# The opening of a graph layer: order of the loads, a shared normalisation and an early release

### What is the reference?

```python
xn = layernorm(x)                                   # by row, eps 1e-5
msg  = segment_sum(xn[src], dst, 6250)              # 200000 gathered rows
mean = msg / maximum(count(dst), 1)
g = relu(relu(mean @ W_l.T + b_l + xn @ W_r.T) @ W_ln.T + xn)
# linear attention, 8 heads of 32: k, v normalised by head
kv = einsum("hnd,hne->hde", ln(k), ln(v)) / 6250    # over all nodes
m = gelu((q @ kv + xn) @ w1 + b1) @ w2 + b2 + xn
x = x + g + m
x = x + ffn(layernorm(x))     # one shared expert, 8 routed, the best 2 of 8
```

### Which lines change?

Five things in the opening are put differently; nothing after it is touched.

1. SyncE loads the chunks of `x` first and `dst` behind them, then the index lists of the first four groups, then the constants. Before, `dst` came first and the index lists last.
2. In each round ScalarE normalises four of the seven tiles (`BY_ACT` = 4) as `x * rs + nb`, with `nb = -mean * rs` in one new instruction of VectorE; VectorE keeps three. ScalarE stores the chunk when both are done.
3. VectorE runs the rounds first, and the work on `dst` behind them.
4. Within that work the groups' ends (`ext`, for which GpSimd waits) come ahead of the bit masks and row numbers. `ext_s` and `extr_s` lie elsewhere for this.
5. TensorE releases the first groups at its very start and not behind the span tables.

```diff
@@ buffers @@
+BY_ACT = 4
-        ext_s, extr_s = flat[:, 0:2 * NS], flat[:, 2 * NS:4 * NS]
+        ext_s = flat[:, (NG + 2) * U:][:, 0:2 * NS]
+        extr_s = onehot[:, :, :, :].rearrange("p a b c -> p (a b c)")[:, 2 * NS:4 * NS]
+        nb_s = sb("nb_s", [P, XCH])
@@ SyncE @@
-            sp.dma_start(dst32_s, dst).then_inc(S["dstin"], 16)
             for c in range(NT // XCH):
                 if c:
                     sp.wait_ge(S["xin"], 16 * c)
                 sp.dma_start(x_s[:, c * XCH:(c + 1) * XCH, :],
...
+            sp.dma_start(dst32_s, dst).then_inc(S["dstin"], 16)
+            for b in range(RING):
+                load_idx(b, NI - 1)
             for to, of in loads:
                 sp.dma_start(to, of).then_inc(S["wts"], 16)
             sp.wait_ge(S["const"], 3)
             sp.dma_start(out[NP:NP + P // 2, :], zero_s[0:P // 2, :]).then_inc(S["ost"], 16)
             sp.wait_ge(S["xnst"], 16 * (NT // XCH))
-            for b in range(RING):
-                load_idx(b, NI - 1)
             sp.wait_ge(S["span"], 2)
@@ ScalarE, in a round @@
                 act.wait_ge(S["ve"], c + 1)
                 nc.scalar.activation(sd_s[:, 0:XCH], ve_s[:, 0:XCH], ACT.Sqrt).then_inc(S["sd"], 1)
+                act.wait_ge(S["nrm"], c + 1)
+                for j in range(BY_ACT):
+                    xj = x_s[:, ds(c * XCH + j, 1), :].squeeze(1)
+                    i = nc.scalar.activation(xj, xj, ACT.Identity, bias=nb_s[:, j:j + 1], scale=rs_s[:, j:j + 1])
+                i.then_inc(S["xna"], 1)
+                act.wait_ge(S["xna"], c + 1)
                 act.wait_ge(S["xn"], c + 1)
@@ VectorE, in a round @@
                 own.step(V.reciprocal(rs_s[:, 0:XCH], sd_s[:, 0:XCH]))
-                for j in range(XCH):
+                V.scalar_tensor_tensor(out=nb_s[:, :], in0=mv_s[:, :, 0:1].squeeze(2), scalar=-1.0, in1=rs_s[:, 0:XCH],
+                                       op0=ALU.mult, op1=ALU.mult).then_inc(S["nrm"], 1)
+                for j in range(BY_ACT, XCH):
@@ VectorE, behind the rounds (taken away ahead of them, where mask and row numbers stood second) @@
+            dve.wait_ge(S["dstin"], 16)
...
+            own.step(pads_first(dst_s))
+            own.step(V.tensor_reduce(ext_s[:, 0:NS], dst_s[:, 0:NS * U].rearrange("p (g u) -> p g u", u=U), AX, ALU.max))
+            own.step(V.tensor_reduce(ext_s[:, NS:], dst_s[:, 0:NS * U].rearrange("p (g u) -> p g u", u=U), AX, ALU.min))
+            V.tensor_scalar(ext_s[:, NS:], ext_s[:, NS:], -1.0, None, ALU.mult).then_inc(S["ext"], 1)
+            own.step(V.tensor_scalar(dst32_s, dst32_s, P - 1, None, ALU.bitwise_and))
+            own.step(pads_first(row_s))
@@ TensorE @@
+            pe.sem_inc(S["pass_"], RING)
             pe.wait_ge(S["wts"], WTS)
             pe.wait_ge(S["const"], 3)
             pe.wait_ge(S["span"], 2)
-            pe.sem_inc(S["pass_"], RING)
```

More of the change, by code:

```diff
@@ L297, in gps_layer @@
         WIDE, SEVERAL = 2 ** RING, 4 ** RING
-        names = """wts const dstin xin xn xnst aggz ext extr span own_dve
+        names = """wts const dstin xin xn nrm xna xnst aggz ext extr span own_dve
             idx0 idx1 idx2 idx3 oneh pass_ added xoneh xpass
@@ L358, in _ @@
                 load_idx(b, NI - 1)
+            for to, of in loads:
+                sp.dma_start(to, of).then_inc(S["wts"], 16)
+            sp.wait_ge(S["const"], 3)
+            sp.dma_start(out[NP:NP + P // 2, :], zero_s[0:P // 2, :]).then_inc(S["ost"], 16)
+            sp.wait_ge(S["xnst"], 16 * (NT // XCH))
             sp.wait_ge(S["span"], 2)
@@ L779, in _ @@
                 dve.sem_inc(S[n], 1)
[L781 to L791, removed]
             with dve.Fori(0, NT // XCH) as c:
@@ L807, in _, with pads_first @@
                 i.then_inc(S["xn"], 1)
+            dve.wait_ge(S["dstin"], 16)
+            def pads_first(to):
+                V.tensor_copy(to[:, 0:2 * U], dst32_s[:, NG * U:])
+                return V.tensor_copy(to[:, 2 * U:], dst32_s[:, 0:NG * U])
+            own.step(pads_first(dst_s))
[4 more added lines that the diff above has]
+            own.step(pads_first(row_s))
             dve.wait_ge(S["wts"], WTS)
```

### What does the profiler show before the change?

The page is one execution under the profiler, slowest core; times in us unless marked ns, Lnnn a source line. Parts: engine busy times, 40 slices in busy tenths (PEclk is TensorE's granted clock), DMA queues, the critical chain, the costliest instruction groups (busy, mean ns, idle before and its releaser), DMA issues.

```text
span 2686.7 us, 51843 instructions
## 1 busy us (share of the span) xinstructions
PE 2346.5 (87%) x12344; PEld 2023.5 (75%) x12345; DVE 1060.6 (39%) x3479; ACT 801.9 (30%) x1897; POOL 1847.6 (69%) x1790
## 2 busy tenths in 40 slices
PE   0688867778779999999999999999999999988998
PEld 0455556666668888888888888888888888877887
DVE  8545443333344343433434343343434334332221
ACT  1233312222223232323333232323323233223332
POOL 2677767777777777777777777777777777751221
PEclk9899978888889999999999999999999999988999
DMA  8333333343345564655556565555656556545764
GB/s 277 87 105 101 107 108 111 107 115 111 103 152 175 146 181 141 182 160 161 176 146 180 141 181 154 168 175 148 180 142 182 151 171 178 147 146 146 216 178 110
DMA packets 256254, 405.91 MB, mean 151 GB/s; under 512 B 70073, under 2 KB 187001, under 8 KB 255578
## 3 DMA queue, kind: packets, MB, share of 16 engines
q0 software_dynamic: 95360, 232.54, 32.2%
q1 hardware_dynamic: 154218, 164.36, 19.0%
q10 hardware_dynamic: 6384, 6.42, 0.7%
HBM read 362.16 MB, written 41.01 MB: 150 GB/s over the span
## 4 chain that ended last, share of the span: by engine, by line
POOL 31%; PE 30%; issue 20%; DMA 7%; DVE 7%; DVEq 2%; POOLq 1%; ACT 0%; SPq 0%; PEldq 0%
POOL region L521 27%; PE p_agg L1408 11%; DMA out_rows<-wkv_s,stok_s 4%; PE p_h L1743 3%; PE p_h L1620 3%; POOL slot_d L543 3%; PE p_y L1594 3%; PE p_agg L1769 2%; DMA region<-xn_d,idx_s 2%; PE p_y L1631 1%; POOL out_rows L552 1%; DMA late<-slot_d 1%; PE p_h L1588 1%; PE p_y L1769 1%; PE p_a L1620 1%
## 5 line engine op out<-in xcount | busy, mean ns | idle before, releaser
L521 POOL DMA_INDIRECT region<-xn_d,idx_s x1568 | 1562.3, 996 | 542.0 <-issue 466.9
L1408 PE MATMUL p_agg<-region,onehot 128*128 128x258 f32 x3136 | 813.7, 416 | 137.9 <-DMA region<-xn_d,idx_s 123.5
L1408 PEld LDWEIGHTS p_agg<-region,onehot 128*128 128x128 f32 x3136 | 639.9, 208 | 261.7 <-issue 132.3
L870 DVE TENSOR_TENSOR onehot<-row_s,iota_s 128x896 f32<-128x896 f32 (+1 forms) x225 | 246.2, 1094 | 172.2 <-issue 169.1
L1631 PE MATMUL p_y<-region 128*128 128x256 f32 x1248 | 282.3, 379 | 0.0
L876 DVE TENSOR_TENSOR late<-late,p_agg 128x258 f32 x176 | 74.6, 424 | 477.4 <-issue 242.7
L696 ACT ACTIVATE work<-p_h,b1s_s 128x128 f32<-128x128 f32 x392 | 112.0, 368 | 503.4 <-PE p_h L1588 503.4
L1631 PEld LDWEIGHTS p_y<-region 128*128 128x128 f32 x1248 | 236.9, 190 | 32.5
L1620 PE MATMUL p_h<-wkv_s,region 128*128 128x256 f32 x936 | 218.1, 383 | 0.8 <-ACT wkv_s L683 0.8
L1594 PE MATMUL p_y<-w2s_s,work 128*128 128x256 f32 x768 | 199.4, 382 | 14.8 <-DVE wkv_s L1088 14.8
L1620 PEld LDWEIGHTS p_h<-wkv_s,region 128*128 128x128 f32 x936 | 174.8, 190 | 23.3 <-issue 1.0
(11 more groups left out here) (256 smaller groups left out, 2900.0 us busy)
## 6 DMA issues: line engine op xcount, KB each, us to landing
region<-in_w1p SPq DMA_DIRECT2D x55, 1024.0 KB, 6.6
region<-in_w2p SPq DMA_DIRECT2D x55, 1024.0 KB
region<-xn_d,idx_s POOLq DMA_INDIRECT x1568
rows_s<-slot_d SPq DMA_DIRECT2D x39, 258.0 KB
region<-in_x SPq DMA_DIRECT2D x7, 896.0 KB, 5.2
xn_d<-region ACTq DMA_DIRECT2D x7, 896.0 KB, 6.6
rows<-in_x SPq DMA_DIRECT2D x49, 128.0 KB
xnr_s<-xn_d SPq DMA_DIRECT2D x49, 128.0 KB
```

The lines of the kernel that those rows point to most:

```text
L521: pool.indirect_dma_start(out=ring[b][:, u, 0:D], out_offset=None, in_=xn_d, in_offset=IND(ap=idx_s[b][:, u:u + 1], axis=0)).then_inc(s_ro ...
L870: return V.tensor_tensor(out, to, rows, ALU.is_equal)
L1408: m = mm(p_agg[b % 2], onehot[:, b % 2, u, :], ring[b][:, u, :], start=u == 0, stop=u == U - 1)
```

### How long did it take before?

| | us |
|---|---|
| time, median of 3 runs | 2691.06 |
| the three runs | 2684.02 to 2691.8 |
| the profiled execution: its own time | 2688.45 |
| its span, from the first to the last instruction | 2686.7 |
| TensorE busy | 2346.5 (87%) |
| GpSimd busy | 1847.6 (69%) |
| VectorE busy | 1060.6 (39%) |
| ScalarE busy | 801.9 (30%) |

### What was predicted before the run?

GpSimd's gathers were taken to bound the key/value stage; gather 22 leaving at 86 instead of 104.0 us (TensorE's first pass deciding over GpSimd's 56 + 27.4 = 83.4) gave 2688.45 - 18.0 = 2670.5 us, range 2662 to 2682.

### What happened to the run time?

Faster: a run takes 0.61% less time than it did.

The changed kernel takes 2669.0 us, the median of six runs (2666.42 to 2675.94), beside 2685.98 us for six runs of the kernel before (2682.48 to 2691.8). The ratio is 0.9939, with a 95% interval of 0.9924 to 0.9954: 16.4 us less (0.0061 x 2686), between 12.4 and 20.4. The forecast was 18.0 us less. The profiled execution took 2671.28 us, 17.2 less than that of before.

The account below looks back on a forecast made before the run.

Parts of the forecast that it names:

- What bounds the stage: Key/value stage, 104 to 340 us: ends when GpSimd has issued its gathers; gather 22 earlier moves everything behind it.
- TensorE follows: Key/value stage: second group starts only 10.7 us earlier; TensorE catches up from 21.0 us of DMA waits, after 2.3 iterations.
- The rival in which it doesn't follow: Key/value stage: VectorE and ScalarE's chain fills the DMA waits' place, only 10.7 us remain, 2677.8 us; chance 0.10.
- TensorE's side: First group: no wait for rows, full clock, 3.3 us; first pass free at 85.4 us, 87.8 at the slow end.
- GpSimd's side: Opening: first gather leaves at 56 us, 21 gathers take 27.4, so gather 22 could leave at 83.4.
- the rival of slower gathers: First 21 gathers: all at 1.62 + 0.30 us beside VectorE, gather 22 at 96.3, 2680.8 us; chance 0.05.
- the 2.6 us of cover between 83.4 and 86: Gather 22: GpSimd ready at 83.4, TensorE's first pass at 86, so lists, ends and first gather have about 2.5 us slack.
- A first gather after 58.6 would cost one for one: Opening: a first gather later than 58.6 us, forecast at 56, delays gather 22 by as much.
- the rounds become bound by loads: Rounds of statistics: start near 6 us, then paced by serial tile loads; last tiles land near 42, last store leaves 48.4.
- ScalarE's step: Rounds: each of ScalarE's four 128x256 activations takes 0.45 us, its whole turn 5.0 us, level with VectorE.
- the rival of longer rounds: Rounds: 0.81 us a step and a second table load make ScalarE's turn 7.7 us, total 2680 us; chance 0.07.
- the rival in which they come too late: Constants land 18 to 20 us later, no gain, chance 0.07; or near 102 us, total 2706, slower, chance 0.04.

Follow-up runs that it names:

- kernel 11: Changed kernel with 28 constants loaded behind the last store, `agg_s` cleared early by GpSimd and ScalarE, two `x` chunk loads in flight: 2659.37 us, ratio 0.9923.
- kernel 3: Changed kernel without ScalarE's share, VectorE normalising all seven tiles of a round: 2675.55 us, ratio 0.9954.
- 4: Changed kernel with the index lists loaded behind the stores, as before the change: 2679.95 us, ratio 0.9969.
- 7: Changed kernel with 28 of the 34 constants loaded behind the last store, with a semaphore of their own: 2663.97 us, ratio 0.9927.
- 1: Changed kernel with TensorE's first release put back behind the span tables: 2690.61 us, ratio 1.001.
- kernel 5: Changed kernel with the groups' ends put back behind the bit masks and row numbers: 2668.35 us, one run.
- 6: Changed kernel with GpSimd's one memset of `agg_s` cut into 49 small ones: 2671.91 us, ratio 0.9967.
- 10: The changed kernel measured again, unaltered, for comparison on one chip: 2668.3 us, ratio 0.9942.
- 8: Changed kernel with both 49 small memsets and 28 constants loaded behind the last store: 2665.77 us, ratio 0.9941.
- kernel 9: Changed kernel with 28 constants loaded behind the last store and `agg_s` cleared early, shared by GpSimd and ScalarE: 2664.26 us, ratio 0.9934.
- 12: Changed kernel with 28 constants loaded behind the last store, measured once more on another chip comparison: 2666.11 us, ratio 0.9937.
- 2: Kernel before the change with only TensorE's first release moved to its start: 2684.05 us, ratio 0.9983.

### Why was the prediction right, and where its steps were not?

**What bounds the stage: right.** "Whatever makes gather 22 earlier moves everything behind it, as long as TensorE can follow" is the table's last two columns. From -2.7 to about +17 us, the timed gain follows gather 22 nearly one for one (4.8 and 4.6, 9.2 and 8.3, 14.7 and 16.4), with 8.4 and 12.4 as the widest miss, of about the interval's half width. The 9.2 us by which TensorE's second group moved lie outside the changed kernel's interval of 12.4 to 20.4. The length from gather 22 to the stop is 265.3 to 271.0 us in all kernels.

**TensorE follows: right, by the step named.** The 10.7 us forecast for the second group's start were taken between two ends of the first group (95.8 was such an end), and there 10.9 were measured; the second group starts only 9.2 us earlier, for the new wait for VectorE. The rest TensorE makes up by 5.9 us fewer waits for rows. The rival in which it doesn't follow is out: even 26.4 us at gather 22 reach the stop in kernel 11 as 24.8.

**TensorE's side: right here, but the reason given isn't enough.** The first group had no wait for rows, took 3.22 us at full clock (3.3 forecast) and was over at 84.9. The prediction let the slow clock go with the stop in front of the group. Kernels 3, 4 and 7 had no such stop either, and their first groups took 4.22, 5.35 and 4.39 us: at its start each matmul took 0.64 us, at its end 0.38. In the kernel before these are the lengths at a granted clock of 0.50 (90.2 to 94.8 us; 1.2 GHz) and of 1.00 (95 to 102 us; 2.4 GHz). So in these kernels the clock rose only within the group, though TensorE had run its preface up to it without a stop. In the changed kernel it had risen by then, which the prediction hadn't asked. Gather 22 didn't hang on it.

**The size: two terms of GpSimd's side were too small.** Forecast were 56 for the first gather, 27.4 us for the 21 gathers, and so 83.4, under TensorE's 86. Measured were 60.21, 29.1 and 89.32. The first term is the last store's way to HBM: taken at the old median of 6.6 us, it took 11.1 (the old maximum was 11.2). Constants beside it are the reason: the last store took 9.0 to 12.9 us where they were issued around it (changed, 1, 3 to 6, 10) and 4.1 to 5.3 us where 28 of them came behind it (7 to 9, 11, 12). The second is the rival of slower gathers, in part: four of the 21 ran beside VectorE's one-hots and a product and took 1.78, 1.36, 1.78 and 1.38 us instead of 0.95. The casts and tables that the prediction had in mind did nothing of the kind: the ten gathers beside them, from 64.13 to 75.46, took 0.95 or 0.96 us each. Together 4.2 + 1.7 = 5.9 us, less the 2.6 us of cover between 83.4 and 86, are the 3.3 that gather 22 came short. "A first gather after 58.6 would cost one for one" is borne out by kernel 3: 7.0 later at gather 1, 6.3 at gather 22.

**The step that failed: "the rounds become bound by loads".** The last store was issued at 47.99 (48.4 forecast), but not for the reason given. The prediction had the row of the cast that sat 9.30 us behind the memset, and let the stall go with the cast: it had the rounds begin with the first chunk, near 6 us, and took nothing for the memset. It didn't go; it passed to the first instruction of the same kind in VectorE's new order, the `TENSOR_SCALAR` at 9.11 (5.57 us, 0.17 in the other rounds). From 14.71 on the rounds ran at their own 5.03 us (5.0 forecast), and each chunk was there before its round. Kernel 3 shows it (VectorE's work counted in full) and kernel 9 shows the loads as the limit just behind. The last chunk landed at 40.0 (42 forecast), so loads alone would have let the last store go 6.4 us behind that, at 46.4. Two errors, the hold left out and the chunks taken too late, met at nearly the right time by chance.

**Smaller terms.** ScalarE's step took 0.52 us (2.07 / 4; 0.45 taken), with one table load a round, so the rival of longer rounds is out. The constants came 0.66 us later, inside the bounds (1.5 taken); the rival in which they come too late is out. (In that rival's sum, 17.3 MB from 12 us on at 189 GB/s end at 103.5, not near 102; nothing hangs on it.) Of the parts, the release is needed, for without it nothing is left (1), and alone it is worth 4.6 (2). Without early lists 8.3 are left (4). Without ScalarE's share 12.4 are left (3), a difference that the trace shows and the times don't. The order of the ends is worth nothing (5). The rounds ahead of the work on `dst` weren't taken out by themselves.

**Open.** With gather 22 18 to 26 us earlier (7, 8, 9, 11, 12) the time gains only 16 to 21 us, so above some 17 us one for one isn't shown. The part behind the stop spreads from 2305 to 2318 us over the profiled executions without order, and each gain is uncertain by 4 to 7 us. Whether something behind the stop takes part of the gain back, or this is chance, wasn't settled.

### What carries over to other kernels?

When a row shows an instruction held by another engine, ask which instruction will stand in its place in the new order before counting the stall as won. Where several producers feed one start (release, lists, stores, tables), find the order in which they come ready; taking away the last one is worth only the distance to the next, and a part that is worth little alone may be what the rest hangs on. A transfer on the path is priced by what will run beside it after the change: move loads that nobody needs yet behind it, and keep two in flight where each waits for the one before. Here both moved the first gather in the trace, but what they gave beyond the changed kernel isn't clear of noise in the times.

### What did the runs show of the hardware?

- **A GpSimd memset holds some VectorE instructions and not others.** So these two engines don't meet at semaphores alone. Beside the memset from 4.00 to 14.65 us the seven statistics took 2.39 us, as without it (2.38); the `TENSOR_SCALAR` of 128x7 behind them took 5.57 us instead of 0.17. The Trainium skill ("SBUF — State Buffer", Who interferes with whom) says that `tensor_scalar` can enter a mode in which it needs the port pair that VectorE shares with GpSimd, which whoever comes first holds for its whole instruction, and that an instruction with at most one SBUF input outside such a mode isn't held; the trace agrees. With 49 memsets in a row, however, VectorE didn't get in between two of them: 7.20 us, until the last was over.
- **Something alike between the all-reduce and VectorE**; that the cause is the same isn't shown. The all-reduce took 3.11 us with VectorE's bit masks and casts beside it and 1.64 with none (kernel 5), and in the changed kernel a cast of 14 elements beside it took 0.80 us instead of 0.17:

```profile
46.49 0.17 DVE L810 CAST dst_s<-work 128x14 int16<-128x14 int32 x1
...
52.45 0.80 DVE L810 CAST row_s<-work 128x14 uint8<-128x14 int32 x1
```

- **Loads that wait for each other leave the DMA engines room.** From 6 to 12 us, ahead of the first store, one chunk at a time moved 154 GB/s in the changed kernel and 164 in kernel 9, two at a time 341 GB/s in kernel 11. The last chunk was issued at 17.2 us there instead of 36.8, with a median time to landing of 5.9 us in both kernels 9 and 11.
- **A granted clock of 1.00 can stand for no record.** TensorE's first group took 5.55 us in kernel 11 and 3.22 in the changed kernel, and the profile shows 1.00 for the whole stretch from 68.85 to 74.40 us. But the trace of kernel 11 has no record of the clock before 73.43, and a stretch without one is shown as 1.00. The group's matmuls (how many, ns at the least, median and most, first and last start) tell more:

```profile
L1429 PE MATMUL p_agg<-region,onehot x10: 636/638/798, 68.9 to 72.9; 128*128 128x258 f32 x10
...
L1429 PE MATMUL p_agg<-region,onehot x4: 381/382/442, 73.3 to 74.0; 128*128 128x258 f32 x4
```

In the kernel before the same matmul took 0.64 us at a granted clock of 0.50 and 0.38 at 1.00. So the first ten ran at the lower level and the last four at the full one: the clock is the cause.
